# Summing both units of a step in one set of matmuls, and counting edges in a product of its own

### What does this kernel compute?

```python
msg = concatenate([x[dst], x[src] - x[dst]], -1)      # 200000 edges, x is 12500 x 32
h = relu(msg @ W1 + b1)                               # 64
h = relu(h @ W2 + b2)                                 # 128
h = relu(h @ W3 + b3)                                 # 64
m = h @ W4 + b4                                       # 32
s = segment_sum(m, dst, 12500)                        # dst is sorted
cnt = segment_sum(ones, dst, 12500)
out = layernorm(x + s / maximum(cnt, 1)[:, None])
```

### What was edited?

The four tiles' matmuls now take both units at once: 128 layer-3 columns (64 of each unit) against 84 one-hot columns. Of the 128 x 84 result the two blocks that pair a unit with its own window are used. Since the column of ones is gone, the edges are counted by one matmul of ones (128 x 1) with all 336 one-hot columns of the step; VectorE reduces its result over the four tiles and adds it to a row `counts` of its own, two more additions a step. At the end a second matmul per strip adds b4 times the counts.

```diff
-        p_agg = ps[0:H3 + 1, 6, 0:WIN]
+        p_agg = ps[:, 6, 0:WIN]
+        p_count = ps[0:1, 7, 0:PT * KN]
...
-                nc.scalar.activation(h3t[:, s % 2, :, :, 0:H3], p_ht.rearrange("p (t h f) -> p t h f", t=UT, h=2), ACT.Copy)\
+                nc.scalar.activation(h3t[:, s % 2, :, :], p_ht.rearrange("p (t f) -> p t f", t=UT), ACT.Copy)\
...
+                    act.wait_ge(s_dst_st, 2 * 16)
+                    nc.scalar.activation(counts[:, :], zero[0:1, 0:1].to_broadcast([1, NPAD]), ACT.Copy).then_inc(s_count0, 1)
...
-                for j in range(PT):
-                    t, h = j % UT, j // UT
-                    summed = nc.tensor.matmul(p_agg[:, h * KN:(h + 1) * KN], h3t[:, v, t, h, :], onehot[:, v, j, :],
-                                              start=t == 0, stop=t == UT - 1)
-                summed.then_inc(s_agg, 1)
+                for t in range(UT):
+                    nc.tensor.matmul(p_agg, h3t[:, v, t, :], onehot[:, v, t, :, :], start=t == 0, stop=t == UT - 1)
+                nc.tensor.matmul(p_count, one_p[:, :], onehot[:, v, :, :, :].rearrange("p t h n -> p (t h n)"),
+                                 start=True, stop=True).then_inc(s_agg, 1)
...
-                    nc.tensor.matmul(ps[i * O:(i + 1) * O, n % 2, 0:w // 4 * NP], w4s[:, :], by_node[:, :, at:at + w // 4],
-                                     start=True, stop=True).then_inc(s_strip[i], 1)
+                    strip = ps[i * O:(i + 1) * O, n % 2, 0:w // 4 * NP]
+                    nc.tensor.matmul(strip, w4s[:, :], by_node[:, :, at:at + w // 4], start=True, stop=False)
+                    nc.tensor.matmul(strip, b4s[:, :], count_by_node[:, :, at:at + w // 4], start=False, stop=True)\
+                        .then_inc(s_strip[i], 1)
...
-                    last = nc.vector.tensor_scalar(onehot[:, v, j, :], iota_g[:, :], dst_rel[:, s * PT + j:s * PT + j + 1], None,
+                    last = nc.vector.tensor_scalar(onehot[:, v, j % UT, j // UT, :], iota_g[:, :], dst_rel[:, s * PT + j:s * PT + j + 1], None,
...
             def add_sums(s):
                 dve.wait_ge(s_agg, s + 1)
+                if s == 0:
+                    dve.wait_ge(s_sum0, 1)
+                    dve.wait_ge(s_sum1, 1)
+                    dve.wait_ge(s_count0, 1)
+                nc.vector.tensor_reduce(tile_count[:, :, :], p_count.rearrange("p (t h n) -> p h n t", t=UT, h=2), AX.X, ALU.add)\
+                    .then_inc(s_counted, 1)
                 for h in range(2):
...
-                    win = sums[:, bass.ds(first, KN)]
-                    nc.vector.tensor_tensor(win, win, p_agg[:, h * KN:(h + 1) * KN], ALU.add).then_inc(s_acc, 1)
+                    win = sums[h * H3:(h + 1) * H3, bass.ds(first, KN)]
+                    nc.vector.tensor_tensor(win, win, p_agg[h * H3:(h + 1) * H3, h * KN:(h + 1) * KN], ALU.add)
+                    if h == 0:
+                        dve.wait_ge(s_counted, s + 1)
+                    seen = counts[0:1, bass.ds(first, KN)]
+                    nc.vector.tensor_tensor(seen, seen, tile_count[:, h, :], ALU.add).then_inc(s_acc, 1)
```

More of the change, by code:

```diff
@@ L100, in build @@
         w3s = sb("w3s", [H2, H3], F32)
-        w4s = sb("w4s", [H3 + 1, O], F32)
-        w4mean = sb("w4mean", [H3 + 1, 1], F32)
+        w4s = sb("w4s", [2 * H3, O], F32)
+        w4mean = sb("w4mean", [2 * H3, 1], F32)
+        b4s = sb("b4s", [1, O], F32)
+        b4mean = sb("b4mean", [1, 1], F32)
+        one_p = sb("one_p", [P, 1], F32)
+        tile_count = sb("tile_count", [1, 2, KN], F32)
+        counts_all = sb("counts", [P, NPAD], F32)
+        counts = counts_all[0:1, :]
         b1s = sb("b1s", [P, 1], F32)
@@ L108, in build @@
         turn_no = sb("turn_no", [P, 2], F32)
-        ring = 2 * PT * KN + PE2 + NC * O
+        ring = 2 * PT * KN + PE2
         region = sb("region", [P, ring + NC * D], F32)
-        onehot = part(region, 0, (2, PT, KN))
+        onehot = part(region, 0, (2, UT, 2, KN))
         pick = part(region[:, :].bitcast(BF16), 4 * PT * KN, (2, PE2))[0:K3, :, :]
-        zc = part(region, 2 * PT * KN + PE2, (NC, O))[0:NP, :, :]
-        rel16 = part(region[:, :].bitcast(I16), 2 * (2 * PT * KN + PE2), (LC,))[0:LP, :]
         x_nat = part(region, ring, (NC * D,))[0:NP, :]
@@ L128, in build @@
         sums_all = sb("sums", [P, NPAD], F32)
[L129 to L136, removed]
+        sums = sums_all
+        src_i = part(counts_all, 0, (SBL, T)).bitcast(I32)
+        src_f = part(counts_all, SBL * T, (SBL, T))
+        dst_i = part(counts_all, 2 * SBL * T, (LC,))[0:LP, :].bitcast(I32)
+        rel_f = part(counts_all, 2 * SBL * T + LC, (LC,))[0:LP, :]
+        rel16 = part(counts_all[:, :].bitcast(I16), 2 * LISTS, (LC,))[0:LP, :]
+        WORK = 8 * UE + 2 * UE + 2 * UE + YC * H1
         work = sb("work", [P, WORK], F32)
@@ L141, in build @@
         h3 = part(work, 8 * UE, (2, UE))
-        h3t = part(work, 10 * UE, (2, PT * (H3 + 1))).rearrange("p v (t h f) -> p v t h f", t=UT, h=2)
+        h3t = part(work, 10 * UE, (2, UT, 2 * H3))
         z_new = [part(work, n * 5 * UE, (YC, H1))[0:NP, :, :] for n in range(2)]
         y_new = [part(work[:, :].bitcast(BF16), n * 10 * UE + 4 * UE, (YC, 3, H1))[0:NP, :, :, :] for n in range(2)]
-        y_res = part(work, 10 * UE + 2 * PT * (H3 + 1), (YC, H1))[0:NP, :, :]
+        y_res = part(work, 12 * UE, (YC, H1))[0:NP, :, :]
         x_t = sb("x_t", [P, 2, 4, NP], F32)
@@ L155, in build @@
         wide = part(xj.rearrange("p r t h f -> p (r t h f)"), 0, (2, CH // 4, NP))
+        zc = part(xj.rearrange("p r t h f -> p (r t h f)"), 2 * CH // 4 * NP, (NC, O))[0:NP, :, :]
         xmean = sb("xmean", [NP, NC], F32)
@@ L186, in build @@
         s_zero, s_wz, s_set, s_w4z, s_pads = sem("zero_set"), sem("w1_zeroed"), sem("pads_set"), sem("w4_zeroed"), sem("xj_pads_set")
+        s_count0 = sem("counts_zeroed")
         s_sum0, s_ready = sem("sums_zeroed"), sem("weights_ready")
@@ L196, in build @@
         s_turned = sem("rows_transposed")
+        s_counted = sem("tiles_counted")
         s_l1 = [sem(f"layer1_unit{n}") for n in range(2)]
@@ L291, in _ @@
             sp.wait_ge(s_w4z, 1)
-            sp.dma_start(w4s[0:H3, 0:O], W4).then_inc(s_w, 16)
-            sp.dma_start(w4s[H3:H3 + 1, 0:O], b4.rearrange("(a n) -> a n", a=1)).then_inc(s_w, 16)
+            for h in range(2):
+                sp.dma_start(w4s[h * H3:(h + 1) * H3, 0:O], W4).then_inc(s_w, 16)
+            sp.dma_start(b4s[:, :], b4.rearrange("(a n) -> a n", a=1)).then_inc(s_w, 16)
             sp.wait_ge(s_set, 1)
@@ L363, in _ @@
             sp.wait_ge(s_acc, added_by(S_N - 1))
-            sp.dma_start(cnt, sums[H3:H3 + 1, 0:N].rearrange("a (p c) -> a p c", c=NC)).then_inc(s_count, 16)
+            sp.dma_start(cnt, counts[0:1, 0:N].rearrange("a (p c) -> a p c", c=NC)).then_inc(s_count, 16)
             for n, (c0, w) in enumerate(CHUNKS):
@@ L438, in _ @@
             act.wait_ge(s_zero, 1)
-            nc.scalar.activation(sums[:, LISTS:NPAD], zero[0:H3 + 1, 0:1].to_broadcast([H3 + 1, NPAD - LISTS]), ACT.Copy)\
+            nc.scalar.activation(sums[:, LISTS:NPAD], zero[:, 0:1].to_broadcast([P, NPAD - LISTS]), ACT.Copy)\
                 .then_inc(s_sum1, 1)
@@ L482, in _ @@
                 split_more(g)
-            act.wait_ge(s_w, 12 * 16)
+            act.wait_ge(s_w, 13 * 16)
             act.wait_ge(s_set, 2)
@@ L540, in _ @@
                     act.wait_ge(s_lists, 1)
-                    nc.scalar.activation(sums[:, 0:LISTS], zero[0:H3 + 1, 0:1].to_broadcast([H3 + 1, LISTS]),
+                    nc.scalar.activation(sums[:, 0:LISTS], zero[:, 0:1].to_broadcast([P, LISTS]),
                                          ACT.Copy).then_inc(s_sum0, 1)
+                    act.wait_ge(s_dst_st, 2 * 16)
+                    nc.scalar.activation(counts[:, :], zero[0:1, 0:1].to_broadcast([1, NPAD]), ACT.Copy).then_inc(s_count0, 1)
             act.wait_ge(s_end, 1)
@@ L757, in _ @@
             by_node = sums[:, 0:N].rearrange("f (p c) -> f p c", c=NC)
+            count_by_node = counts[:, 0:N].rearrange("f (p c) -> f p c", c=NC)
             def messages(n):
@@ L853, in weights @@
             def weights():
-                dve.wait_ge(s_w, 12 * 16)
+                dve.wait_ge(s_w, 13 * 16)
+                nc.vector.tensor_reduce(b4mean[:, :], b4s[:, :], AX.X, ALU.add)
                 link(nc.vector.tensor_reduce(w4mean[:, :], w4s[:, 0:O], AX.X, ALU.add))
+                nc.vector.tensor_scalar(b4mean[:, :], b4mean[:, :], -1.0 / O, None, ALU.mult)
                 link(nc.vector.tensor_scalar(w4mean[:, :], w4mean[:, :], -1.0 / O, None, ALU.mult))
+                nc.vector.tensor_scalar(b4s[:, :], b4s[:, :], b4mean[:, 0:1], None, ALU.add)
                 nc.vector.tensor_scalar(w4s[:, 0:O], w4s[:, 0:O], w4mean[:, 0:1], None, ALU.add).then_inc(s_ready, 1)
@@ L898, in _ @@
             rows_stored(dve, s_zst)
-            nc.vector.memset(h3t[:, :, :, :, H3:H3 + 1], 1.0).then_inc(s_lists, 1)
```

(10 more changed lines are left out.)

### What did one profiled run look like?

The page is one execution under the profiler, slowest core; times in us unless marked ns, Lnnn a source line. Parts: engine busy times, 40 slices in busy tenths (PEclk is TensorE's granted clock), DMA queues, the critical chain, the costliest instruction groups (busy, mean ns, idle before and its releaser), DMA issues.

```text
span 2374.2 us, 26206 instructions
## 1 busy us (share of the span) xinstructions
PE 1370.9 (58%) x7024; PEld 685.9 (29%) x7024; DVE 591.3 (25%) x2434; ACT 567.7 (24%) x853; POOL 1503.0 (63%) x1581
## 2 busy tenths in 40 slices
PE   3227656556555655655665565565555556556677
PEld 2113323222222322322332232232222223233243
DVE  4103222222222222222222222222222222222234
ACT  5212222222222222222222222222222222222233
POOL 5766666666666666666666666666666666666631
PEclk7556777777767767766766777777777677767687
DMA  6212222222222222222222222222222222222221
GB/s 181 59 34 47 52 48 48 48 48 48 52 48 48 48 48 47 49 48 50 50 48 48 48 48 47 48 48 49 51 45 51 48 48 47 47 48 48 51 55 34
DMA packets 139404, 122.20 MB, mean 51 GB/s; under 512 B 84787, under 2 KB 88262, under 8 KB 139035
## 3 DMA queue, kind: packets, MB, share of 16 engines
q0 software_dynamic: 50016, 50.01, 11.7%
q1 hardware_dynamic: 88559, 68.75, 11.2%
q10 hardware_dynamic: 682, 1.75, 0.3%
HBM read 110.29 MB, written 10.03 MB: 51 GB/s over the span
## 4 chain that ended last, share of the span: by engine, by line
another core or an unknown queue 68%; ACT 8%; PE 7%; issue 5%; DVE 1%; ACTq 1%; DVEq 1%; POOL 0%; POOLq 0%
ACT work L509 5%; PE ps L697 2%; ACT work L501 2%; PE ps L705 2%; PE ps L724 1%; PE ps L713 1%; ACT work L516 1%; DVE region L930 1%; PE ps L765 0%; DVEq L942 0%; ACTq L499 0%; PE ps L775 0%; ACTq L500 0%; PE ps L670 0%
## 5 line engine op out<-in xcount | busy, mean ns | idle before, releaser
L386 POOL DMA_INDIRECT xj<-z_rows,src_t x1483 | 1407.9, 949 | 752.7 <-issue 400.3
L713 PE MATMUL ps<-cst,work 128*128 128x128 f32 x784 | 166.1, 348 | 615.3 <-ACT work L516 591.4
L516 ACT ACTIVATE work<-ps,b3s 128x512 f32<-128x512 f32 x196 | 134.7, 687 | 1324.8 <-remote 1267.4
L705 PE MATMUL ps<-work,w3s 128*64 128x512 f32 x784 | 384.0, 866 | 38.8 <-ACT work L509 38.4
L697 PE MATMUL ps<-work,w2s 64*128 64x512 f32 x784 | 294.4, 836 | 106.3 <-ACT work L501 83.2
L920 DVE COPY work<-ps 128x512 f32<-128x512 f32 x194 | 134.2, 692 | 834.1 <-remote 734.5
L713 PEld LDWEIGHTS ps<-cst,work 128*128 128x128 f32 x784 | 106.1, 172 | 681.9 <-ACT work L516 645.8
L509 ACT ACTIVATE work<-ps,b2s 128x512 f32<-128x512 f32 x392 | 259.5, 686 | 169.6 <-remote 151.0
L724 PE MATMUL ps<-region,work 128*65 128x42 f32 x3136 | 290.9, 268 | 7.1 <-DVE sums L944 3.7
L724 PEld LDWEIGHTS ps<-region,work 128*65 128x65 f32 x3136 | 283.3, 181 | 28.9 <-issue 28.9
L944 DVE TENSOR_TENSOR sums<-sums,ps 65x42 f32 x392 | 76.5, 195 | 836.3 <-remote 603.8
(11 more groups left out here) (80 smaller groups left out, 202.3 us busy)
## 6 DMA issues: line engine op xcount, KB each, us to landing
dstb<-dst_rows SPq DMA_DIRECT2D x196, 252.0 KB
xj<-z_rows,src_t POOLq DMA_INDIRECT x1483
ywin<-y_rows SPq DMA_DIRECT2D x392, 15.8 KB
y_rows<-work SPq DMA_DIRECT2D x6, 672.0 KB
z_rows<-work SPq DMA_DIRECT2D x6, 448.0 KB
region<-in_x ACTq DMA_DIRECT2D x1, 1400.0 KB
out<-region SPq DMA_DIRECT2D x6, 224.0 KB
xj<-in_x,src_t POOLq DMA_INDIRECT x80
```

Source lines behind the costliest of these rows:

```text
L386: pool.indirect_dma_start(out=xj[:, u, j % UT, j // UT, 0:w], out_offset=None, in_=rows, in_offset=bass.IndirectOffsetOnAxis(ap=cols[:, j: ...
L516: nc.scalar.activation(h3[:, v, :], p_h3, ACT.Relu, bias=b3s[:, 0:1]).then_inc(s_r3, 1)
L705: nc.tensor.matmul(p_h3[h * H3:(h + 1) * H3, :], w3s[:, :], h2[:, s % 2, h, :], start=True, stop=True).then_inc(s_l3, 1)
L713: turned = nc.tensor.transpose(p_ht[:, t * T:(t + 1) * T], h3[:, s % 2, t * T:(t + 1) * T], ident)
```

### What were the times without the change?

| | |
|---|---|
| measured time | 2400.48 us (2399.26 to 2402.7, 3 runs) |
| profiled execution | 2376.05 us, span 2374.2 us |
| TensorE matmul / weight load | 1370.9 us (58%) / 685.9 us (29%), 7024 records each |
| VectorE / ScalarE / GpSimd | 591.3 us (25%) / 567.7 us (24%) / 1503.0 us (63%) |
| TensorE's granted clock, mean | 0.712 of full speed |

### Did it help?

Run time went up by 3.2%.

The kernel after took 2461.61 us, against 2392.33 us for the kernel before timed beside it (medians of ten runs each): the ratio after to before is 1.0325, with a 95% interval of 1.0279 to 1.0371. That is 69 us slower. The profiled execution took 2473.45 us (span 2471.6 us) against 2376.05 us (2374.2 us) before.

A forecast was written before the change was run, and what follows sets the result against it. The prediction took TensorE, working through a hidden backlog, to bound the loop: +0.23 us x 196 steps = +45 us for the window sum, plus 8 us for clearing counts and end matmuls, giving 2450 us, range 2380 to 2505.

The forecast's parts named there:

- clearing the counts: Once on ScalarE, 12,584 columns on one partition: at most 17 us, partly hidden; 8 us counted together with the doubled message matmuls.
- the doubled message matmuls at the end: Message stage at the kernel's end: counted at 8 us together with clearing the counts.
- TensorE is the limit of the loop: Steady loop: TensorE bounds the 11.6 us step despite recorded idle time, so added window-sum time lengthens the kernel, +45 us.
- a hidden backlog of TensorE: Steady loop, layer 3: true matmul ends lie well behind modelled ones; the relu starts at 1209.74 after a 4.34 us wait.
- the window sum with the count: TensorE, each loop step: 1.48 us before, 1.71 us after; +0.23 us x 196 steps = +45 us.
- The rival of the prediction: TensorE's window sum: whole latency per record, six fewer save 0.44 us a step, about 2315 us; chance of faster 0.22.
- VectorE's reduction and two more additions a step: VectorE in the loop: perhaps 1 us a step, for which it has room; TensorE's wait for additions 3.7 us in all.

### Why the prediction's number held and its reason did not

The prediction, 2450 us, came near the measured 2461.61 us by luck: it put 45 us on the loop, whose pace did not change, and 8 us on the end of the kernel together with clearing the counts, where the end alone took 79 us more. The two errors cancel in part.

- **The main cause, which it missed.** The prediction counted 8 us for clearing the counts and for the doubled message matmuls at the end together. Of the 97 us between the two profiled executions the end alone makes 79 us (28.8 to 107.9 us from the first message matmul). A chunk of messages is computed in four strips of 32 columns of the array. Every strip's W4 matmul (128 rows) is now followed by a b4 matmul (1 row), and the four strips, which had run side by side in 1.9 us a chunk, run one matmul at a time: 14.4 us a chunk, at the same granted clock of 0.50. With the b4 matmuls left out the kernel is level with the one before (ratio 0.9999); with all W4 matmuls of a chunk ahead of its b4 matmuls, the message matmuls take 3.65 us a chunk and the kernel is 0.5% slower than before, 11 us in the end stage; with the alternation kept but b4 and the counts filled up with zero rows to 128, it is level (0.9996, interval 0.9958 to 1.0034), and a chunk takes 3.33 us at a clock of 0.51. The last two runs isolate the cause: matmuls of different row counts taking turns. Neither the 1-row matmuls nor the turns alone stop the overlap.
- **A rule that bears on it.** The Trainium skill, "TensorEngine Tiling (Array Packing)", Key Properties, says "Mode switching requires drain": changing the tiling mode, and not just the tile, drains TensorE. If a 1-row and a 128-row matmul count as two modes, which no run here shows by itself, the trace agrees: 1.80 us for each matmul when the two kinds take turns, against 1.9 us for four of one kind.
- **Step that failed: "TensorE is the limit of the loop".** The prediction read late relus (a layer-3 matmul recorded as done at 1204.88 us, its relu at 1209.74) as a hidden backlog of TensorE, and let every added microsecond of TensorE lengthen the kernel, +45 us in all. The loop's pace did not move: 413 gathers per 600 us before and after. With two gathers a step instead of eight, the kernel before falls from 2397 to 1038 us and a step from 11.6 to 4.50 us, with TensorE full at a granted clock of 1.00. So it is the eight gathers that hold the real loop at 11.6 us a step, and TensorE has time to spare in it. Nor is the lower clock enough to fill a step: in proportion to the granted clock of 0.71 before and 0.73 after, TensorE would need 6.3 and 7.0 us a step, and at 0.50 it would need 9.0 and 10.2 us (estimates from the 4.50 and 5.09 us at 1.00). Only behind the last gather does the prediction's step hold: there the change costs 12 us before the first message matmul.
- **Term that was too small.** The prediction put the window sum with the count at +0.23 us a step, 1.71 us after 1.48. Where TensorE is the limit (two gathers a step) it is +0.59 us, and 113 us in all. Eight records of 84 columns take 0.95 us where sixteen of 42 took 1.02 us, and the two count records of 336 columns add 0.65 us. So the time before was set too high, by records from a loop in which TensorE had idle time and a lower clock. Merging the units saved almost nothing: a record of 84 columns with a weight load of 128 columns takes 119 ns, nearly twice the 64 ns of one of 42 with a load of 65. Which of the two widths sets this no run separates; a record of 336 columns with a load of one takes 325 ns.
- **The rival of the prediction** (every record pays its whole latency, so six records fewer save 0.44 us a step, 2315 us) did not come about: with TensorE full a step takes 0.59 us longer, and in the real loop the pace is the same.
- **What it had right.** VectorE's reduction and two more additions a step do not change the pace of the loop, although TensorE's wait for them grows from 3.7 to 56.6 us in all. Clearing the counts took 10.67 us on ScalarE, once, under the 17 us that were allowed for it.

Left open: why a step takes 11.6 us with eight gathers, when GpSimd's records (0.95 us and a gap of 0.30 us a gather) make 10.0 us for eight and TensorE needs 4.50 to 5.09 us at full clock. GpSimd itself is held up, for 287.9 of 1800 us in the kernel before. TensorE waits for the relu of layer 3, and this relu waits 1056.7 us for something that the trace can't name; whether the matmuls in front of it end late or the relu learns of it late, no run shows. The runs show that the gathers cause it, not by which resource.

### What carries over to other kernels?

Before matmuls on different column strips get a partner of another row count, look whether they overlap now: eight records of one line in the time of two is overlap that a 1-row matmul between them can end. Put matmuls of one row count together, or fill the small operand with zero rows; here the first gave back all but 0.5% of the 3%, and the second all of it within the interval. And test which engine sets a loop's pace by taking work off the suspected rival (fewer gathers) before pricing changes on an engine whose records show idle time, and price the short stage behind the loop as carefully as the loop: 79 us were lost in what had been 29 us.

### What was not expected of the hardware?

- A 1-row matmul that takes turns with a 128-row one costs far more than its own time: per chunk, 1.9 us of overlapped W4 matmuls became 14.4 us; the same work with 128 rows for both took 3.33 us at a clock of 0.51, and 1.84 us at 1.00.
- Records that fill TensorE (97.29 of 98 us) did not raise its clock: it stayed at 0.50 through the message stage of the kernel after. Overlap of the strips alone did not raise it either: the stage stayed at 0.50 in the kernel before (W4 with 65 rows) and with all W4 matmuls of a chunk ahead of its b4 matmuls. It rose from 0.51 to 1.00 with 128 rows for both, and from 0.50 to 1.00 with the b4 matmuls left out (W4 alone, 128 rows). What raised it no run isolates.
- With eight indirect gathers a step, ScalarE and VectorE wait for events that the trace can't name, the relu of layer 3 up to 12.72 us, and TensorE waits for this relu; with two a step the same relu waits 1.95 us for a named matmul.
